# A transformer block on eight cores: the input load split in two, and the first LayerNorm's fill moved one tile later

**Profiler page.** How to read it: one execution, slowest core, us unless ns; L and a number is a source line. 1 busy time by engine, 2 the same in 40 slices (tenths; PEclk the granted TensorE clock), 3 DMA queues, 4 the chain that set the end, 5 groups by cost and what they waited for, 6 DMA issues and landing times.

```text
span 2387.4 us, 22206 instructions; the slowest of 8 cores (2371.8 to 2387.4 us)
## 1 busy us (share of the span) xinstructions
PE 1405.3 (59%) x5879; PEld 457.5 (19%) x5984; DVE 768.7 (32%) x1500; ACT 1253.8 (53%) x2369; POOL 95.2 (4%) x182
## 2 busy tenths in 40 slices
PE   1467765656665664663257666665667466746535
PEld 0122221111111121221013222211212121212212
DVE  1711111351244125333852111125312621262372
ACT  0055557777777777100012666577778687842002
POOL 0000000000000000000000000000000000000000
PEclk9677776977888797897579767787879698978968
DMA  6011111323432343456025011122324133515614
GB/s 99 9 18 18 18 19 18 80 36 61 81 71 40 75 75 58 91 100 126 0 40 119 9 18 18 18 40 58 55 65 92 37 62 75 102 24 104 124 26 93
DMA packets 46873, 135.82 MB, mean 57 GB/s; under 512 B 5648, under 2 KB 5776, under 8 KB 46752
## 3 DMA queue, kind: packets, MB, share of 16 engines
q0 software_dynamic: 27424, 100.67, 25.3%
q1 hardware_dynamic: 19328, 33.72, 4.3%
HBM read 218.26 MB, written 16.78 MB: 98 GB/s over the span
## 4 chain that ended last, share of the span: by engine, by line
PE 44%; issue 19%; DVE 17%; DMA 10%; ACT 9%; DVEq 1%; ACTq 1%; POOL 0%; SPq 0%; POOLq 0%
PE sg L473 11%; PE pacc L381 10%; ACT e_scr L491 6%; PE pacc L824 6%; PE pacc L568 5%; PE pacc L785 5%; DMA xr_stage<-x_cm 4%; DMA wbuf<-wpk 3%; DMA qb<-x_cm 3%; PE pacc L836 2%; PE pacc L617 2%; DVE ar L752 2%; DVE ar L738 2%; DVE ar L707 1%; DVE ln L322 1%
## 5 line engine op out<-in xcount | busy, mean ns | idle before, releaser
L491 ACT ACTIVATE e_scr<-sg 128x1024 bf16<-128x1024 f32 x1024 | 1036.3, 1021 | 309.3 <-PE sg L473 308.7
L473 PE MATMUL sg<-kb,qb 64*128 64x512 bf16 x2048 | 398.9, 473 | 444.8 <-ACT e_scr L491 444.8
L381 PE MATMUL pacc<-ln,wbuf 128*128 128x512 bf16 x1002 | 233.6, 395 | 11.5 <-DVE qb L424 6.9
L824 PE MATMUL pacc<-ar,wbuf 128*128 128x512 bf16 x499 | 154.9, 463 | 104.2 <-ACT e_scr L491 51.5
L473 PEld LDWEIGHTS sg<-kb,qb 64*128 64x128 bf16 x2048 | 70.4, 98 | 741.3 <-issue 741.3
L491 ACT ACTIVATION_READ_ACCUMULATOR e_scr<-sg 128x1 f32 x1024 | 205.5, 201 | 0.0
L785 PE MATMUL pacc<-ar,wbuf 128*128 128x512 bf16 x494 | 133.9, 422 | 116.0 <-DVE prevc L767 102.2
L159 POOL DMA_DIRECT2D wbuf<-wpk x176 | 93.2, 531 | 2274.0 <-PE sg L473 876.3
L848 ACT ACTIVATE rt_scr<-pacc 128x512 f32<-128x512 f32 x64 | 38.4, 599 | 274.4 <-PE pacc L824 274.4
L836 PE MATMUL pacc<-ar,wbuf 128*128 128x512 bf16 x498 | 136.9, 422 | 39.1 <-DMA wbuf<-wpk 37.4
L568 PE MATMUL pacc<-ln,wbuf 128*128 128x512 bf16 x492 | 130.4, 407 | 40.7 <-DVE opt L596 36.2
(11 more groups left out here) (77 smaller groups left out, 1067.1 us busy)
## 6 DMA issues: line engine op xcount, KB each, us to landing
wbuf<-wpk POOLq DMA_DIRECT2D x176, 512.0 KB, 5.7
xr_stage<-x_cm SPq DMA_DIRECT2D x64, 256.0 KB, 5.5
out_cm<-out_stage SPq DMA_DIRECT2D x64, 256.0 KB, 4.3
qb<-x_cm POOLq DMA_DIRECT2D x2, 4096.0 KB, 34.4
ident_sb<-ident_in SPq DMA_DIRECT2D x1, 64.0 KB, 3.1
ones_sb<-ones_in SPq DMA_DIRECT2D x1, 32.0 KB, 1.9
indic_sb<-indic_in SPq DMA_DIRECT2D x1, 32.0 KB, 6.2
bqkv_sb<-bqkv SPq DMA_DIRECT2D x1, 12.0 KB, 10.5
```

Source lines behind the costliest of these rows:

```text
L381: lambda e, gq=gq, dcl=dcl, cc=cc, tt=tt, half=half: e.matmul(PA(half), wtile(gq, dcl, cc), ln[:, cc * 2048 + tt * 512: cc * 2048 + (tt + ...
L473: lambda e, p=p, lc=lc, mh=mh, n=n, r0=r0, g=g: e.matmul(sgs[g][:, n * 512:(n + 1) * 512], qb[r0:r0 + 64, p * 2048 + lc * 128: p * 2048 + ...
L491: lambda e, ab=ab, col=col, g=g, zt=zt: e.activation(e_scr[:, ab * 1024:(ab + 1) * 1024], sgs[g][:, :], AF.Exp, scale=float(SCALE), accum_ ...
L824: lambda e, gqr=gqr, dcl=dcl, cc=cc, pfr=pfr: e.matmul(PA(pfr), wtile(gqr, dcl, cc), ar1[:, 12288 + cc * 512: 12288 + (cc + 1) * 512], sta ...
```

**Starting point.**

- two timed runs: 2387.59 and 2480.66 us, median 2434.13 us
- the profiled execution's own time: 2388.89 us
- its span on the slowest core (core 4): 2387.4 us
- spans of the 8 cores: 2371.8 to 2387.4 us
- TensorE matmul busy: 1405.3 us (59%)
- ScalarE busy: 1253.8 us (53%)
- VectorE busy: 768.7 us (32%)
- loads of x into `qb`: 2, 4096 KB each as written, 34.4 us median to landing
- mean granted TensorE clock, core 4: 0.800

**Task.**

```python
def layernorm(x):                        # mean and variance over the 1024 channels
    return (x - x.mean(-1, keepdims=True)) / sqrt(x.var(-1, keepdims=True) + 1e-5)

def attn(x):                             # 16 heads of 64
    q, k, v = split((x @ w_in.T + b_in).reshape(b, l, 16, -1), 3, axis=-1)
    att = softmax(einsum('blhd,bmhd->blmh', q, k) / 8, axis=2)
    opt = einsum('blmh,blhd->blhd', att, v).reshape(b, l, d)
    return opt @ w_out.T + b_out

def ffn(x):                              # x_prev: x moved by one position
    xr = mu_r * x + (1 - mu_r) * x_prev
    xk = mu_k * x + (1 - mu_k) * x_prev
    return sigmoid(xr @ W_r) * (square(relu(xk @ W_k)) @ W_v)

x = x + attn(layernorm(x))
x = x + ffn(layernorm(x))
```

**Modification.** The load of x becomes two DMAs of four chunks each, on a semaphore each, and both the sums on TensorE and the squares on VectorE wait only for the half that holds their chunk. The eight pairs of VectorE operations that write `ln` for tile tt-1 are emitted behind ScalarE's Ln and Exp of tile tt, ahead of VectorE's wait for them; those of tile 3 come at the end, followed by a new `yield 3`. The operations themselves are the same.

```diff
         def gen_s2a(si):
-            nonlocal x_cast_cnt
             w.wait("gpsimd", "t_mm", att_last_t)
-            x_cast_cnt = w.op(
+            cast0 = w.op(
                 "gpsimd",
                 lambda g, si=si: g.dma_start(
-                    bass.AP(qb, 0, [[16384, 128], [2048, 8], [1, 2048]]),
-                    bass.AP(x_cm, si * C * T, [[2048, 128], [128 * 2048, 8], [1, 2048]])),
+                    bass.AP(qb, 0, [[16384, 128], [2048, 4], [1, 2048]]),
+                    bass.AP(x_cm, si * C * T, [[2048, 128], [128 * 2048, 4], [1, 2048]])),
                 inc="g_x", inc_amt=16)
+            cast1 = w.op(
+                "gpsimd",
+                lambda g, si=si: g.dma_start(
+                    bass.AP(qb, 4 * 2048, [[16384, 128], [2048, 4], [1, 2048]]),
+                    bass.AP(x_cm, si * C * T + 4 * 128 * 2048,
+                            [[2048, 128], [128 * 2048, 4], [1, 2048]])),
+                inc="g_x2", inc_amt=16)
             yield 2
+
+            def emit_ln(tt):
+                w.wait("vector", "t_mm", x2slots_free[0])
+                w.wait("vector", "t_mm", x2slots_free[1])
...
             for tt in range(4):
                 sg = tt % 3
-                w.wait("tensor", "g_x", x_cast_cnt)
...
                 for cc in range(NCH):
+                    w.wait("tensor", "g_x" if cc < 4 else "g_x2",
+                           cast0 if cc < 4 else cast1)
                     mm_s1 = w.op("tensor",
...
-                    w.wait("vector", "g_x", x_cast_cnt)
+                    w.wait("vector", "g_x" if cc < 4 else "g_x2",
+                           cast0 if cc < 4 else cast1)
...
                 sc_a = w.op("scalar", lambda e: e.activation(
                     t32_s[:, :], xr_stage[:, 512:1024], AF.Exp, scale=-0.5), inc="sc_dn")
+                if tt > 0:
+                    emit_ln(tt - 1)
                 w.wait("vector", "sc_dn", sc_a)
...
-                w.wait("vector", "t_mm", x2slots_free[0])
-                w.wait("vector", "t_mm", x2slots_free[1])
-                lnv = None
-                w.wait("vector", "t_mm", ln_free_t)
-                for cc in range(NCH):
...
-                ln_fill_v[tt] = lnv
-                x2slots_free[0] = 0
                 yield 5
+            emit_ln(3)
+            yield 3
```

More of the change, by code:

```diff
@@ L124, in build_program @@
     sgs = [sg0, sg1, sg2]
-    sem_names = ["g_x", "g_w0", "g_w1", "g_w2", "g_w3", "s_ld", "s_xr0", "s_xr1",
-                 "s_st0", "s_st1", "t_mm", "v_dn", "sc_dn"]
+    sem_names = ["g_x", "g_x2", "g_w0", "g_w1", "g_w2", "g_w3", "s_ld", "s_xr0",
+                 "s_xr1", "s_st0", "s_st1", "t_mm", "v_dn", "sc_dn"]
     sems = {n: A(nc.semaphore(n)) for n in sem_names}
@@ L235, in gen_s2a @@
         def gen_s2a(si):
-            nonlocal x_cast_cnt
             w.wait("gpsimd", "t_mm", att_last_t)
-            x_cast_cnt = w.op(
+            cast0 = w.op(
                 "gpsimd",
                 lambda g, si=si: g.dma_start(
-                    bass.AP(qb, 0, [[16384, 128], [2048, 8], [1, 2048]]),
-                    bass.AP(x_cm, si * C * T, [[2048, 128], [128 * 2048, 8], [1, 2048]])),
+                    bass.AP(qb, 0, [[16384, 128], [2048, 4], [1, 2048]]),
+                    bass.AP(x_cm, si * C * T, [[2048, 128], [128 * 2048, 4], [1, 2048]])),
                 inc="g_x", inc_amt=16)
-            yield 2
+            cast1 = w.op(
[5 more added lines that the diff above has]
+                inc="g_x2", inc_amt=16)
+            yield 2
+            def emit_ln(tt):
+                w.wait("vector", "t_mm", x2slots_free[0])
+                w.wait("vector", "t_mm", x2slots_free[1])
+                lnv = None
+                w.wait("vector", "t_mm", ln_free_t)
+                for cc in range(NCH):
+                    sl0 = (cc % 2) * 512
+                    w.op("vector",
+                         lambda e, cc=cc, tt=tt, sl0=sl0: e.tensor_tensor(
+                             e_scr[:, sl0:sl0 + 512],
+                             qb[:, cc * 2048 + tt * 512: cc * 2048 + (tt + 1) * 512],
+                             ab2_bf[:, :], op=OP.mult),
+                         inc="v_dn", lag=2)
+                    lnv = w.op("vector",
+                               lambda e, cc=cc, tt=tt, sl0=sl0: e.tensor_tensor(
+                                   ln[:, cc * 2048 + tt * 512: cc * 2048 + (tt + 1) * 512],
+                                   e_scr[:, sl0:sl0 + 512],
+                                   mb2_bf[:, :], op=OP.subtract),
+                               inc="v_dn")
+                ln_fill_v[tt] = lnv
+                x2slots_free[0] = 0
             for tt in range(4):
                 sg = tt % 3
-                w.wait("tensor", "g_x", x_cast_cnt)
                 w.wait("tensor", "s_ld", n_const)
```

**Estimate beforehand.** The prediction took VectorE to bound both stretches after the load lands; 10.6 us from moved fills plus 3.6 us from the split load made 14.2 us, cut to 11 us off 2388 us: 2377 us, between 2364 and 2396 us.

**Effect.** The kernel needs nearly the same time, 0.42% less.

| | before | after |
|---|---|---|
| median of all runs | 2396.47 us (34 runs) | 2387.62 us (35 runs) |
| the profiled execution's own time | 2388.89 us | 2384.15 us |
| its span on the slowest core | 2387.4 us (core 4) | 2382.6 us (core 3) |
| TensorE matmul busy | 1405.3 us | 1442.6 us |
| VectorE busy | 768.7 us | 769.1 us |

The ratio of after to before is 0.9958, with a 95% interval of 0.9943 to 0.9972: 10.1 us faster on a time before of 2396.47 us, between 6.7 and 13.7 us. The ratio leaves disturbed runs out, so it is not exactly that of the medians. TensorE's larger busy sum is mostly a matter of records: the page after has 5984 matmuls, the page before 5879 of the same 5984.

The account below looks back on a forecast made before the run.

Parts of the forecast that it names:

- 5.3 us in each sequence can go: Fill of tile tt-1 runs during ScalarE's 1/sqrt of tile tt: 5.3 us less VectorE waiting per sequence, 10.6 us in all.
- VectorE bounds this stretch too: Around the second sequence's LayerNorm, VectorE was taken to bound the time, so its 5.3 us was counted in full.
- the split load saves 1.8 us in each sequence: Four of eight plain sums behind the load's landing go ahead of it: 1.8 us per sequence, 3.6 us in all.
- The discount of 3 us: From 14.2 us down to 11 us, for left-over first-sequence work in the second and a microsecond for a second DMA issue.
- The chances: Whole time: faster by over 2% 0.02, within 2% 0.95, slower by over 2% 0.03.
- the 14.2 us that the change can reach: Sum over both sequences: 10.6 us from the moved fills and 3.6 us from the split load.
- The way to end slower: Later second-sequence fills push back evictions, split loads land later; 4 us for each of two loads, nothing gained: 2396 us.

**Why the prediction was right, and which of its terms was too large.**

The forecast was 11 us less than 2388 us, a ratio of 0.995, with no change beyond 2%. The measured ratio is 0.9958, 10.1 us less (6.7 to 13.7 us). The forecast time of 2377 us lies under the measured median of 2387.62 us because it was taken from 2388 us, the time of one profiled execution, while the median before is 2396.47 us. The difference was forecast well and its base was low.

**The main cause.** The gain is VectorE's waits for ScalarE's Ln and Exp, which the fill of the tile before now covers. Before, VectorE waited 15.3 us in 8 tiles for that Exp; after, 4.8 us in 2. With the later fill alone and one load the kernel ran at 0.9956 of before; with the split load alone at 1.0. With the instructions in the order of the change, but VectorE waiting for the Exp ahead of the fill, it ran at 1.0017. In that run the three tiles behind the first took 55.17 us, against 49.82 us with the overlap and 54.48 us before. In the first sequence VectorE's own order is what bounds the stage: its last fill stands ahead of the eviction that the first projections need, so what VectorE does not wait goes off the time. From the landing to the end of the last fill it was 76.1 us before and 70.4 us after. VectorE was busy for 53.3 of these 76 us before; beside ScalarE it waited there for TensorE's sums of squares, 8.9 us in 12 times, and those waits stay (8.6 us with the fill moved alone).

**The step "5.3 us in each sequence can go" was right, a little large.** In the first sequence tiles 1 to 3 took 4.7 us less after the change (54.48 to 49.82 us), and 4.9 us less with the fill moved alone. The missing half microsecond goes with the new order and not with the overlap: with VectorE waiting for the Exp ahead of the fill, the three tiles were 0.7 us longer than before. 0.4 us of it is in tile 1, whose squares and sums of squares took 6.0 us in place of 5.6 us, with the overlap and without it; why they do is open. In the second sequence the same three tiles took 86.8 us after the change and 92.0 us before (single cores 85.8 to 87.0 and 91.4 to 92.8 us), 5.2 us less, and 86.2 us with the fill moved alone. The whole stretch from the issue of the second load to the first projection became 5.5 us shorter with the fill moved alone and 5.3 us shorter with the whole change, so the left-over work of the first sequence, mixed in there, took nothing back that can be seen. That VectorE bounds this stretch too, as the forecast said, is true of its greater part only: on core 4 before, VectorE was busy for 31.7 of 40 us from 1140 us on, but for 9.7 of the last 45 us ahead of 1290 us, where the chain goes through TensorE and three weight loads of about 5 us each. That part was passed through unchanged, and the gain ahead of it was kept.

**The step "the split load saves 1.8 us in each sequence" was the mis-sized term.** The four early sums did leave the path: behind the landing there are 1.87 us of plain sums, where there were 3.57 us. But from the landing to the end of tile 0's sums the gain is 1.1 us, not 1.7 us, because the sums that are left ran slower. TensorE's first sums of 512 columns follow each other every 0.43 us, its level of 1.2 GHz, and later ones every 0.22 us, its level of 2.4 GHz. Before, it reached the higher level within tile 0 on every core (at 46.10 us on core 4, whose sums had begun at 41.97 us), and the later pairs of sums of squares there came every 1.12 us. After, four sums were followed by about 10 us of waiting for the second half, and on five cores of eight all of tile 0 ran at the lower level, with a pair every 1.33 us: 6.85 us from the landing to the end of its sums. The other three cores, which rose within tile 0, took 6.2 to 6.4 us and so gained nearly the whole 1.7 us. With TensorE kept busy up to the landing by 48 extra sums, the one core whose extra sums ended in time took 5.59 us for tile 0, against 6.86 us. The Trainium skill says in "TensorE: Matmul & The Clock Gate", section "What's actually happening", that "the default state is throttled, and activity releases the throttle"; the traces agree, with 0.43 us and 0.22 us between sums. In the second sequence the split load alone shortened the stretch by 2.0 us in the medians, which is inside the spread between cores, and it does not add to the fill's gain there (200.1 us with both, 199.9 us with the fill alone). In the whole time the split load does not show: 1.0, from 0.998 to 1.002.

**The discount of 3 us was right in size by luck.** It was made for mixed-in work and for the second DMA issue. Neither was seen to cost anything in the two stages: the first load lands at 40.8 us with two issues and at 41.1 us with one, and the second lands 29.9 us behind its issue with two and 29.4 us with one. What the discount covered in fact was the oversized term of the split load, 3.6 us, of which the whole time shows nothing.

**The chances were right, and the reason given for them was not exact.** It said that the whole stage's waits are far from the 48 us that 2% is; TensorE's wait for the load alone is 42.0 us. What is far from 48 us is the 14.2 us that the change can reach.

**The way to end slower was refuted.** It had the later fills pushing back evictions and the split load landing 4 us later. The stretch of the second sequence got shorter, and neither landing moved by more than about half a microsecond.

**One thing stays open.** With the load split and VectorE waiting for the Exp ahead of the fill, the first stage, from the landing to the last fill, is 0.4 us and the second sequence's stretch 1.4 us shorter than before, yet the ratio is 1.0017, about 4 us the other way. With the split load alone they are 1.1 and 2.0 us shorter, and the ratio is 1.0. Part of this may be noise, since the first interval begins at 0.9997. But the stretch between the two stages, from the last fill of the first sequence to the issue of the second load, took 970.2 to 974.1 us in the medians of the four kernels with two loads for each sequence, and 966.6 and 964.4 us in the two with one. Single cores spread there over 21 us, with one profiled execution of each kernel. So a cost of the split load in that stretch is neither shown nor ruled out.

**What to carry to other kernels.**

Where one engine bounds a stage and waits in every tile for a short answer of another, look for finished work of the tile before to put between the question and the answer; the gain is the wait, counted once for each tile that has a predecessor, and only while that engine bounds the stage. Splitting a load helps by the work that can be moved ahead of the last byte and no more, and here that was too small to see in the whole time. Take the base of a forecast from the median of many runs where one is to be had, and forecast the difference.

**What the runs showed of the hardware that was not expected.**

Moving matmuls ahead can slow the ones that stay. TensorE's first sums of this program run one in 0.43 us, although the granted clock is printed as 1.00 there: the clock's records begin at 46.10 us on core 4 before and at 48.07 us on core 4 after, and those are the points at which the sums get faster. After, the spacing of tile 1's plain sums falls there from 0.43 to 0.22 us; before, the sums of squares take 0.55 to 0.63 us ahead of that point and 0.38 us behind it. So at the start of this program the spacing of matmuls tells the rate, and the printed clock does not. In the run with the extra sums, core 4 reached the higher rate while they ran (its records begin at 32.12 us), and with no pause ahead of the second half the rate stayed high through tile 0.
